# Attention scores of four key tiles, then their values: groups of four instead of two, and the sum of the weights begun on VectorE

## Chip, cores and metric

The kernel runs on one core of a Trainium2 chip. The metric is device time in microseconds (us), the median of several executions; lower is better. TensorE does the matrix products, ScalarE the activations, VectorE and GpSimd elementwise work, and SyncE issues the transfers. The profile calls them PE, ACT, DVE, POOL and SP.

## What is computed

Two graph layers on x of 16 batches, 1024 nodes and 256 channels. The change touches the first one alone, a residual attention layer:

```python
Wg = adj * A_s                      # A_s from tanh of differences of node means
g = relu(einsum('bcn,bnm->bcm', fea, Wg) * para)
q = g as (B, 4 heads, N, 64);  k, v = (x @ kv_w) as (B, 4 heads, N, 64)
attn = softmax(einsum('bhnd,bhmd->bhnm', q, k) * scale, axis=-1)
x = layernorm(x + einsum('bhnm,bhmd->bhnd', attn, v))
```

The second layer (normalised adjacency, two dense layers with batch norms, layer norm) is the same in both kernels.

## The kernel before

Every engine has its program written out by hand, and engines meet at semaphores that count (`wait(pe, s["exp_done"], n)`). `over_batches` runs a body for batch 0, a loop for batches 1 to 14, and the body once more for batch 15. A batch goes through these stages on TensorE.

- `g_product` (L750): eight steps n, each of twelve matmuls over w_hi, w_lo, x_hi, x_lo into `sc_ps`. Step n needs `w_low(n)`, the rest that VectorE leaves after ScalarE's `w_high(n)`. They come from a chain per tile: `distance` and `tanh_half` on ScalarE, `weigh` on VectorE, `w_high` on ScalarE, `w_low` on VectorE, through a ring `scr` of three. In between the last head of the batch before is finished.
- The rest of the keys and the values are projected (`k_piece`, `v_product`), mixed with `max_scores` of head 0: scores of query tile n, of which VectorE takes the row maxima (`maxima`). A transpose (`transpose_maxima`) and a negation (`maxima_row`) turn them into a row that is stored into the query operand `qb`.
- Four heads. For key tile i, `scores` writes 128x1024 scores to one of two buffers of `sc_ps`: part 0 (qa, ka) and part 1 (qb, kb) for each half of the columns, so four matmuls of 512 columns. ScalarE's `exponential` turns a tile into `probs`, a ring of four (PR). `values` multiplies it with v into `pv_ps` in full fp32: two matmul instructions, which the trace records as four matmuls. Maxima of the next head are computed between the scores: 16 halves per head through the two halves of `mx_ps`, so that a max matmul waits until VectorE has reduced the half two before it. `MAX_HALVES` says how many stand ahead of each unit of scores.

A head goes in four pairs of key tiles: scores of pair p, then values of pair p-1. The values of a head's last pair stand in the next head. The denominators need the sum of the eight tiles of weights: GpSimd adds tiles 0 to 6 into `psum` with six `tensor_tensor` (L304), VectorE adds tile 7 (`add_last`, L561), and TensorE sums over partitions with a product by ones (`sum_up`, L841). ScalarE copies that (`den_copy`, L386), TensorE transposes it (`transpose_sums`, L849), VectorE inverts it (`invert_sums`, L567), and after `transpose_back` (L857) of the head itself VectorE adds it to the result (`add_head`, L579). During head 3 the next batch is prepared: x is transposed in two halves, its high parts `xt_high` and `w_high` are copied by ScalarE, `xt_low`, `weigh` and `w_low` run on VectorE, and the first keys are projected (`k_product`). `sum_up` of head 3 stands inside step 1 of the next `g_product`.

Of the kernel before, what the change touches and what calls it, by code (L numbers as in the profile page):

```python
# [8 lines left out]
ALU = mybir.AluOpType  # L9
# [45 lines left out]
def attention_layer(nc, x, adj, para, kv_w, sums, x1):  # L55
# [15 lines left out]
    POOL_ADDS = T - 2  # L71

# [9 lines left out]
    with ExitStack() as ctx:  # L82
# [55 lines left out]
        def other(h):  # L138
# [8 lines left out]
            "ql_done", "qr_done", "max_done", "merged", "row_done", "pool_added", "acc_done", "sum_ready", "rden_done",  # L147
# [97 lines left out]
        def _(pool):  # L245
# [41 lines left out]
            def body(b, last):  # L287
# [8 lines left out]
                for h in range(HEADS):  # L296
                    for k in range(1, POOL_ADDS + 1):
                        done = POOL_ADDS * (4 * b + h) + k - 1
                        if k == 1:
                            wait(pool, s["sum_ready"], 4 * b + h - 1)  # L300
                        else:
                            wait(pool, s["pool_added"], done)
                        wait(pool, s["exp_done"], 32 * b + 8 * h + k + 1)
                        pool.tensor_tensor(psum[:, h % 2, :], probs[:, 0, :] if k == 1 else psum[:, h % 2, :],  # L304
                                           probs[:, k % PR, :], ALU.add).then_inc(s["pool_added"], 1)
# [7 lines left out]
        def _(act):  # L313
# [47 lines left out]
            def exponential(b, h, i):  # L361
# [43 lines left out]
            def prepare(b, h, p):  # L405
# [4 lines left out]
                if (h, p) == (3, 0):  # L410
                    xt_high(b, 0)
                    w_high(b, 0)
# [3 lines left out]
                if (h, p) == (3, 2):  # L416
                    w_high(b, 2)
                    distance(b, 3)
                    tanh_half(b, 3)
                    k_high(b, 0)  # L420
                    k_high(b, 1)

            def body(b, last):
# [32 lines left out]
                for h in range(HEADS):  # L456
                    for p in range(PAIRS):
                        exponential(b, h, 2 * p)
                        exponential(b, h, 2 * p + 1)
                        if before and h == 0 and p < 2:  # L460
                            normalise(b - 1, range(4 * p, 4 * p + 4))
                        if not last:
                            prepare(b + 1, h, p)
                        if h and p == 0:
                            head_copy(b, h - 1)
                        if h and p == SUM_PAIR:
                            den_copy(b, h - 1)
# [24 lines left out]
        def _(dve):  # L492
# [64 lines left out]
            def add_last(b, h):  # L557

                wait(dve, s["exp_done"], 32 * b + 8 * h + 8)
                wait(dve, s["pool_added"], POOL_ADDS * (4 * b + h + 1))  # L560
                nc.vector.tensor_tensor(psum[:, h % 2, :], psum[:, h % 2, :], probs[:, (T - 1) % PR, :], ALU.add)\  # L561
                    .then_inc(s["acc_done"], 1)
# [30 lines left out]
            def body(b, last):  # L593

                before = not isinstance(b, int) or b > 0
                if before:
                    add_last(b - 1, HEADS - 1)
# [19 lines left out]
                maxima(b, 0, range(0, 4))  # L617
                k_low(b, 2)
                maxima(b, 0, range(4, 5))
                k_low(b, 3)  # L620
                maxima(b, 0, range(5, T))
                maxima_row(b, 0)
                maxima(b, 1, range(T))
                maxima_row(b, 1)

                for h in (1, 2):
                    maxima(b, h + 1, range(0, 1))
                    add_last(b, h - 1)
                    maxima(b, h + 1, range(1, 4))
                    maxima(b, h + 1, range(4, 7))  # L630
                    invert_sums(b, h - 1)
                    maxima(b, h + 1, range(7, T))
# [5 lines left out]
                add_last(b, 2)  # L638
                if not last:
                    weigh(b + 1, 1)  # L640
                    xt_low(b + 1, 0)
                    w_low(b + 1, 0)
                    xt_low(b + 1, 1)
                    weigh(b + 1, 2)
                    w_low(b + 1, 1)
                invert_sums(b, 2)
                if not last:
                    w_low(b + 1, 2)
# [3 lines left out]
                add_head(b, 2)  # L652
# [17 lines left out]
            add_last(B - 1, HEADS - 1)  # L670
# [6 lines left out]
        def _(pe):  # L677
# [59 lines left out]
            def g_product(b):  # L737
# [98 lines left out]
            def sum_up(b, h):  # L836

                wait(pe, s["acc_done"], 4 * b + h + 1)
# [21 lines left out]

            def prepare(b, h, p):

                if (h, p) == (3, 0):
                    transpose_x(b, 0)
                if (h, p) == (3, 1):
                    transpose_x(b, 1)
                if (h, p) == (3, 2):
                    k_product(b)

            def body(b, last):  # L870
# [18 lines left out]
                for h in range(HEADS):  # L889
# [3 lines left out]
                    def maxes(p, k):  # L893
                        for j in itertools.islice(halves, MAX_HALVES[h][p][k] if more else 0):
                            max_scores(b, h + 1, j // NH, [j % NH])

                    for p in range(PAIRS):
                        i = 2 * p
# [784 lines left out]
```

## Time and profile before

| | |
|---|---|
| median of three runs | 2901.39 us (2900.33 to 2902.35) |
| the profiled execution | 2902.2 us, its span 2900.2 us |
| TensorE busy | 2735.8 us, 94% |
| VectorE busy | 1982.4 us, 68% |
| ScalarE busy | 1657.1 us, 57% |
| GpSimd busy | 1276.2 us, 44% |
| mean granted TensorE clock | 0.976 |

Busy time of TensorE is modelled, since matmuls overlap: a matmul that lasts 0.39 us starts 0.23 us after the one before it. Distances between starts tell what one costs, and they are used below.

### The profile page before, as it was taken

What the parts mean: (1) busy time and instruction counts of PE and PEld (TensorE: products, weight loads), DVE (VectorE), ACT (ScalarE), POOL (GpSimd) and SP (SyncE); (2) the same over time, 40 slices, a digit from 0 to 9 for tenths busy, and PEclk for the clock granted to TensorE, in tenths of its full rate; (3) what the DMA queues carried; (4) which work ended last, traced back from release to release, by engine and by line L of the source; (5) the groups of instructions that cost most, each with busy time, mean ns of one, the idle gap of its engine ahead of it and who ended that gap; (6) DMA issues with size and microseconds to landing.
All of it is one profiled execution on the core that took longest, in us unless ns stands there. A gap on an engine that the chain in (4) does not pass through costs nothing. (4 is left out here: it accounts for less than half of the span.)

```text
span 2900.2 us, 39341 instructions
## 1 busy us (share of the span) xinstructions
PE 2735.8 (94%) x12436; PEld 1850.9 (64%) x12436; DVE 1982.4 (68%) x2843; ACT 1657.1 (57%) x2146; POOL 1276.2 (44%) x684
## 2 busy tenths in 40 slices
PE   7999999999999999999999999998699999989964
PEld 5565665656656565665656656564588888878854
DVE  6787786877868687786877868685533333338878
ACT  6566575766657666575766657664422222227768
POOL 3755647565475756647575575746200000000015
PEclk9999999999999999999999999999799999999985
DMA  4123222232222223222232222220323222305556
GB/s 138 59 82 104 76 72 73 72 101 84 72 76 77 75 80 99 82 72 67 78 95 89 72 76 72 80 61 27 116 102 116 87 87 91 109 18 197 186 230 256
DMA packets 128223, 276.21 MB, mean 95 GB/s; under 512 B 12208, under 2 KB 62384, under 8 KB 124592
## 3 DMA queue, kind: packets, MB, share of 16 engines
q1 hardware_dynamic: 128176, 275.62, 29.6%
q8 instruction: 25, 0.41, 0.1%
q14 instruction: 22, 0.18, 0.0%
HBM read 178.79 MB, written 62.98 MB: 83 GB/s over the span
## 5 line engine op out<-in xcount | busy, mean ns | idle before, releaser
L304 POOL TENSOR_TENSOR psum<-psum,probs 128x1024 f32<-128x1024 f32 x320 | 783.6, 2449 | 149.9 <-ACT probs L372 130.6
L372 ACT ACTIVATE probs<-sc_ps 128x1024 f32<-128x1024 f32 x512 | 505.6, 1023 | 419.8 <-PE sc_ps L815 367.1
L544 DVE TENSOR_REDUCE mx<-mx_ps 128x1 f32<-128x512 f32 x768 | 521.6, 690 | 318.0 <-PE mx_ps L784 316.2
L831 PE MATMUL pv_ps<-probs,v 128*64 128x512 f32 x2048 | 492.4, 604 | 0.0
L815 PE MATMUL sc_ps<-qa,ka 128*128 128x512 f32 x1024 | 387.2, 404 | 0.0
L815 PE MATMUL sc_ps<-qb,kb 128*128 128x512 f32 x1024 | 381.0, 395 | 0.5
L784 PE MATMUL mx_ps<-ka,qa 128*128 128x512 f32 x768 | 316.8, 423 | 8.7 <-DVE mx L544 3.1
L831 PEld LDWEIGHTS pv_ps<-probs,v 128*64 128x64 f32 x2048 | 125.7, 136 | 224.5 <-issue 194.1
L815 PEld LDWEIGHTS sc_ps<-qa,ka 128*128 128x128 f32 x1024 | 187.8, 188 | 105.5 <-issue 64.1
L1170 DVE TENSOR_TENSOR agg_lo<-ag_ps,agg_hi 128x1024 fp32r<-128x1024 f32 x32 | 39.2, 1225 | 313.5 <-ACT agg_hi L1097 313.4
L784 PEld LDWEIGHTS mx_ps<-ka,qa 128*128 128x128 f32 x768 | 140.1, 187 | 173.2 <-issue 77.9
L512 DVE SCALAR_TENSOR_TENSOR scr<-scr,adj_ring 128x1024 f32<-128x1024 f32 x128 | 223.1, 1743 | 29.2 <-ACT scr L333 29.0
L304 POOL TENSOR_TENSOR psum<-probs 128x1024 f32<-128x1024 f32 x64 | 153.2, 2393 | 198.7 <-ACT probs L372 198.7
L1066 POOL TENSOR_TENSOR rstd<-veps,neg_half_b 128x4 f32<-128x4 f32 x1 | 1.0, 1007 | 517.3 <-DVE veps L1186 517.3
L517 DVE TENSOR_TENSOR w_lo<-scr,w_hi 128x1024 fp32r<-128x1024 f32 x128 | 224.2, 1752 | 5.0 <-ACT w_hi L339 5.0
L815 PEld LDWEIGHTS sc_ps<-qb,kb 128*128 128x128 f32 x1024 | 191.3, 188 | 46.8 <-issue 6.1
L750 PE MATMUL sc_ps<-w_hi,x_hi 128*128 128x512 f32 x512 | 207.3, 405 | 7.0 <-DVE w_lo L517 7.0
L1097 ACT ACTIVATE agg_hi<-ag_ps 128x1024 fp32r<-128x1024 f32 x32 | 32.9, 1029 | 313.1 <-PE ag_ps L1258 300.6
L750 PE MATMUL sc_ps<-w_lo,x_hi 128*128 128x512 f32 x512 | 200.7, 392 | 0.0
L750 PE MATMUL sc_ps<-w_hi,x_lo 128*128 128x512 f32 x512 | 200.3, 391 | 0.0
L284 POOL TENSOR_TENSOR qb<-scr,qa 64x1024 fp32r<-64x1024 f32 x64 | 151.8, 2373 | 93.9 <-ACT scr L354 91.4
L268 POOL TENSOR_TENSOR rstd<-veps,neg_half 128x8 f32<-128x8 f32 x16 | 26.4, 1653 | 370.6 <-DVE veps L52 370.6
(194 smaller groups left out, 5557.6 us busy)
## 6 DMA issues: line engine op xcount, KB each, us to landing
adj_ring<-in_adj_dram SPq DMA_DIRECT2D x128, 512.0 KB, 3.7
pre_scratch<-pre SPq DMA_DIRECT2D x28, 1024.0 KB, 4.5
pre<-pre_scratch SPq DMA_DIRECT2D x28, 1024.0 KB, 4.9
x<-in_x_dram SPq DMA_DIRECT2D x16, 1024.0 KB, 5.6
kb<-ka SPq DMA_DIRECT2D x64, 256.0 KB, 3.3
qa<-qa SPq DMA_DIRECT2D x64, 256.0 KB, 3.1
res<-in_x_dram SPq DMA_DIRECT2D x16, 1024.0 KB, 5.6
x_scratch<-res SPq DMA_DIRECT2D x16, 1024.0 KB, 4.5
```

Source lines behind the costliest of these rows:

```text
L284: pool.tensor_tensor(qb[h][own(h), :], scr[own(h), h // 2, :], qa[h][own(h), :].bitcast(F32), ALU.subtract).then_inc(s["ql_done"], 1)
L304: pool.tensor_tensor(psum[:, h % 2, :], probs[:, 0, :] if k == 1 else psum[:, h % 2, :], probs[:, k % PR, :], ALU.add).then_inc(s["pool_ad ...
L372: nc.scalar.activation(probs[:, i % PR, :], sc_ps[:, t % 2, :], ACT.Exp, scale=SCALE)\
L512: nc.vector.scalar_tensor_tensor(d, d, -1.0, adj_ring[:, n % AR, :], ALU.add, ALU.mult)\
L517: nc.vector.tensor_tensor(w_lo[:, n % WR, :], scr[:, n % DR, :], w_hi[:, n % WR, :].bitcast(F32), ALU.subtract).then_inc(s["wlo_done"], 1)
L544: nc.vector.tensor_reduce(mx2[:, nh, n:n + 1], mx_ps[:, nh, :], AX.X, ALU.max)\
L750: ins = nc.tensor.matmul(sc_ps[:, c, cols], lhsT, rhs, start=n == 0 and k == 0, stop=n == T - 1 and k == 2)
L784: nc.tensor.matmul(out, qa[h][rows, n * P:(n + 1) * P], ka[h][rows, nh * BANK:(nh + 1) * BANK], start=True, stop=True).then_inc(s["mx_read ...
L815: ins = nc.tensor.matmul(sc_ps[:, t % 2, cols], k[:, keys], q[:, cols], start=part == 0, stop=part == 1)
L831: ins = nc.tensor.matmul(pv_ps[nh * HD:(nh + 1) * HD, h % 2, :], v[:, i, h * HD:(h + 1) * HD], probs[:, i % PR, nh * BANK:(nh + 1) * BANK] ...
L1097: nc.scalar.activation(agg_hi[:, :, j * BANK:(j + 1) * BANK], ag_ps[:, j, :, :], ACT.Copy)\
L1170: nc.vector.tensor_tensor(agg_lo[:, :, cols], ag_ps[:, j, :, :], agg_hi[:, :, cols].bitcast(F32), ALU.subtract)\
```

## The change

TensorE takes scores of four key tiles and then the values of the same four, twice per head, so a head ends with its own values. `MAX_HALVES` is a new table: eight halves of maxima in either group, one ahead of each unit of two score matmuls, two or three ahead of the first and none ahead of the last. `sum_up` of the head before stands ahead of the first group's values, `transpose_sums` after its second value tile, `transpose_back` ahead of the second group's values. VectorE now adds tiles 0 and 1 (`add_first`), and GpSimd adds tiles 2 to 7, six operations as before. The waits of `exponential` are adapted. In `g_product` `sum_up` moves from the middle to the end of step 1, and waits for GpSimd's last add. `k_low(2)` and `k_low(3)` move behind all maxima of head 0, and VectorE's and ScalarE's preparation steps of the next batch take another order.

```diff
-    MAX_HALVES = [[[0, 1, 1], [2, 1, 1, 1, 1], [2, 1, 1, 1, 1], [1, 1, 0, 0, 0]]] + \
-        2 * [[[0, 1, 1, 1, 1], [1, 1, 1, 1, 0], [2, 1, 1, 1, 1], [1, 1, 0, 0, 0]]]
-    SUM_PAIR, DEN_PAIR, BACK_PAIR = 1, 2, 3
+    MAX_HALVES = [[[3, 1, 1, 1, 1, 1], [2, 1, 1, 1, 1, 1, 1, 0]]] + 2 * [[[2, 1, 1, 1, 1, 1, 1, 0]] * 2]
+    GT = 4
...
-                    for k in range(1, POOL_ADDS + 1):
+                    for k in range(2, T):
+                        wait(pool, s["pool_added"], POOL_ADDS * (4 * b + h) + k - 2)
+                        if k == 2:
+                            wait(pool, s["first_added"], 4 * b + h + 1)
                         wait(pool, s["exp_done"], 32 * b + 8 * h + k + 1)
...
-                if i < PR - 1:
-                    wait(act, s["pool_added"], POOL_ADDS * (4 * b + h - 1) + i + PR)
-                elif i == PR - 1:
-                    wait(act, s["acc_done"], 4 * b + h)
+                if i < PR:
+                    wait(act, s["pool_added"], POOL_ADDS * (4 * b + h - 1) + i + PR - 1)
+                elif i < PR + 2:
+                    wait(act, s["first_added"], 4 * b + h + 1)
                 else:
-                    wait(act, s["pool_added"], POOL_ADDS * (4 * b + h) + max(1, i - PR))
+                    wait(act, s["pool_added"], POOL_ADDS * (4 * b + h) + i - PR - 1)
...
-            def add_last(b, h):
-
-                wait(dve, s["exp_done"], 32 * b + 8 * h + 8)
-                wait(dve, s["pool_added"], POOL_ADDS * (4 * b + h + 1))
+            def add_first(b, h):
+                wait(dve, s["exp_done"], 32 * b + 8 * h + 2)
+                wait(dve, s["sum_ready"], 4 * b + h - 1)
+                nc.vector.tensor_tensor(psum[:, h % 2, :], probs[:, 0, :], probs[:, 1, :], ALU.add)\
+                    .then_inc(s["first_added"], 1)
...
-                        if before and n == 1 and c == 0:
-                            sum_up(b - 1, HEADS - 1)
                     ins.then_inc(s["g_step"], 1)
+                    if before and n == 1:
+                        sum_up(b - 1, HEADS - 1)
...
-                wait(pe, s["acc_done"], 4 * b + h + 1)
+                wait(pe, s["pool_added"], POOL_ADDS * (4 * b + h + 1))
...
+                    for g in range(T // GT):
+                        group = range(GT * g, GT * (g + 1))
+                        units = [(n, (0, 1), [nh]) for n in group for nh in range(NH)]
+                        if g == 0 and h == 0:
+                            units[0:2 * NH] = [(n, [1], range(NH)) for n in (0, 1)]
+                        elif g == 0:
+                            units[0:NH] = [(0, [part], range(NH)) for part in (0, 1)]
+                        if (h, g) == (3, 0) and not last:
+                            transpose_x(b + 1, 0)
                         for k, (n, parts, part_halves) in enumerate(units):
-                            maxes(p, k)
+                            maxes(g, k)
                             scores(b, h, n, parts, part_halves)
+                            if (h, g, k) == (3, 1, 2 * NH - 1) and not last:
+                                k_product(b + 1)
+                        if (h, g) == (3, 0) and not last:
+                            transpose_x(b + 1, 1)
+                        if more and g == 1:
+                            transpose_maxima(b, h + 1)
+                        if h and g == 0:
+                            sum_up(b, h - 1)
+                        if h and g == 1:
+                            transpose_back(b, h - 1)
+                        for i in group:
+                            if h and i == 2:
+                                transpose_sums(b, h - 1)
+                            values(b, h, i)
```

On TensorE, at the end of head 1 of a batch, before: the last pair's scores (L815) with the last two max matmuls (L784), the transpose of the maxima (L793), the turn back of head 0 (L857), the values (L831) of tiles 4 and 5, and then head 2's scores.

```order
L784 MATMUL mx_ps<-ka,qa 128x512
L815 MATMUL sc_ps<-qa,ka 128x512
L815 MATMUL sc_ps<-qb,kb 128x512
L815 MATMUL sc_ps<-qa,ka 128x512
L815 MATMUL sc_ps<-qb,kb 128x512
L815 MATMUL sc_ps<-qa,ka 128x512
L815 MATMUL sc_ps<-qb,kb 128x512
L793 MATMUL mx_ps<-ident,mxs 8x128
L857 MATMUL pv_ps<-ident,heads_t 128x128 x4
L831 MATMUL pv_ps<-probs,v 64x512 x4
L815 MATMUL sc_ps<-qa,ka 128x512 x2
```

And the same place in the changed kernel (scores are L810 now, maxima L779, their transpose L788, the turn back L852, values L826):

```order
L779 MATMUL mx_ps<-ka,qa 128x512
L810 MATMUL sc_ps<-qa,ka 128x512
L810 MATMUL sc_ps<-qb,kb 128x512
L810 MATMUL sc_ps<-qa,ka 128x512
L810 MATMUL sc_ps<-qb,kb 128x512
L788 MATMUL mx_ps<-ident,mxs 8x128
L852 MATMUL pv_ps<-ident,heads_t 128x128 x4
L826 MATMUL pv_ps<-probs,v 64x512 x8
L779 MATMUL mx_ps<-ka,qa 128x512 x2
```

Between the last max matmul and the transpose that needs its reduction there stood six score matmuls and now stand four; four value tiles follow instead of two, and the next head opens with two max matmuls.

On VectorE, during head 3 of a batch, before: `weigh` is L512, `add_last` L561, `xt_low` L504, `w_low` L517, `invert_sums` L567.

```order
L512 SCALAR_TENSOR_TENSOR scr<-scr,adj_ring 128x1024
L561 TENSOR_TENSOR psum<-psum,probs 128x1024
L512 SCALAR_TENSOR_TENSOR scr<-scr,adj_ring 128x1024
L504 TENSOR_TENSOR xT_lo<-mx_ps,xT_hi 128x2x512
L517 TENSOR_TENSOR w_lo<-scr,w_hi 128x1024
L504 TENSOR_TENSOR xT_lo<-mx_ps,xT_hi 128x2x512
L512 SCALAR_TENSOR_TENSOR scr<-scr,adj_ring 128x1024
L517 TENSOR_TENSOR w_lo<-scr,w_hi 128x1024
L567 RECIPROCAL rden<-pv_ps 128x2x4
```

The same place in the changed kernel, where `add_first` is L560 and the inversion L566:

```order
L512 SCALAR_TENSOR_TENSOR scr<-scr,adj_ring 128x1024
L504 TENSOR_TENSOR xT_lo<-mx_ps,xT_hi 128x2x512
L512 SCALAR_TENSOR_TENSOR scr<-scr,adj_ring 128x1024
L517 TENSOR_TENSOR w_lo<-scr,w_hi 128x1024
L560 TENSOR_TENSOR psum<-probs 128x1024
L566 RECIPROCAL rden<-pv_ps 128x2x4
L504 TENSOR_TENSOR xT_lo<-mx_ps,xT_hi 128x2x512
```

GpSimd's six adds of head 3 can start only after L560, which stands behind `w_low` of tile 0; before, they needed two exponentials and no operation of VectorE.

## Rows read from the trace of the kernel before

**Rows 1.** One batch: us; busy PE, PEld, DVE, ACT, POOL; clock; DMA share, GB/s

```profile
650.20:774.80 124.60, 122.13 (x567) 75.52 (x565) 95.68 (x143) 80.75 (x102) 74.58 (x31) 1.00 0.27 81
```

**Rows 2.** Timeline of PE, head 1: start us, us, what, count

```profile
712.20 0.40 PE L784 MATMUL mx_ps<-ka,qa 128*128 128x512 f32 x1
712.53 1.94 PE L831 MATMUL pv_ps<-probs,v 128*64 128x512 f32 x8
714.40 0.50 PE L784 MATMUL mx_ps<-ka,qa 128*128 128x512 f32 x1
714.73 0.39 PE L815 MATMUL sc_ps<-qa,ka 128*128 128x512 f32 x1
714.96 0.40 PE L815 MATMUL sc_ps<-qb,kb 128*128 128x512 f32 x1
...
720.62 0.40 PE L815 MATMUL sc_ps<-qb,kb 128*128 128x512 f32 x1
721.10 0.50 PE L784 MATMUL mx_ps<-ka,qa 128*128 128x512 f32 x1
721.44 0.40 PE L815 MATMUL sc_ps<-qa,ka 128*128 128x512 f32 x1
```

**Rows 3.** Timeline of PE, head 3 and the next `g_product`

```profile
751.67 1.20 PE L815 MATMUL sc_ps<-qa,ka 128*128 128x512 f32 x4
...
771.19 3.65 PE L831 MATMUL pv_ps<-probs,v 128*64 128x512 f32 x16
774.78 0.50 PE L750 MATMUL sc_ps<-w_hi,x_hi 128*128 128x512 f32 x1
...
780.22 0.64 PE L841 MATMUL pv_ps<-psum,ones_a 128*32 128x256 f32 x8 [1.06 <-DVE psum L561]
```

**Rows 4.** Timeline of DVE, head 1

```profile
720.36 4.07 DVE L544 TENSOR_REDUCE mx<-mx_ps 128x1 f32<-128x512 f32 x6 [2.64 <-PE mx_ps L784]
...
727.67 0.17 DVE L548 TENSOR_REDUCE mxs<-mx 128x8 f32<-128x16 f32 x1
```

**Rows 5.** Timeline of PE, stretch before and at the start of head 0

```profile
687.01 0.73 PE L784 MATMUL sc_ps<-ka,qa 64*128 64x512 f32 x2 [0.81 <-DVE mxs L539]
...
690.81 1.08 PE L815 MATMUL sc_ps<-qa,ka 128*128 128x512 f32 x4
...
697.54 1.08 PE L831 MATMUL pv_ps<-probs,v 128*64 128x512 f32 x4
```

**Rows 6.** Timeline of ACT, same place

```profile
691.01 1.03 ACT L358 ACTIVATE v<-mx_ps 128x1024 f32<-128x1024 f32 x1 [2.16 <-PE mx_ps L681]
```

**Rows 7.** Timeline of ACT, head 3 and the next `g_product`

```profile
753.44 1.94 ACT L372 ACTIVATE probs<-sc_ps 128x1024 f32<-128x1024 f32 x2 [0.84 <-PE sc_ps L815]
755.26 1.03 ACT L316 ACTIVATE xT_hi<-mx_ps 128x1024 fp32r<-128x1024 f32 x1
...
757.12 0.61 ACT L380 ACTIVATE heads_t<-pv_ps 128x512 f32<-128x512 f32 x1
...
780.92 0.38 ACT L386 ACTIVATE heads_t<-pv_ps 128x256 f32<-128x256 f32 x1 [2.03 <-PE pv_ps L841]
```

**Rows 8.** Timeline of POOL, head 3

```profile
761.40 2.40 POOL L304 TENSOR_TENSOR psum<-psum,probs 128x1024 f32<-128x1024 f32 x1 [0.16 <-POOL psum L304]
764.24 2.91 POOL L304 TENSOR_TENSOR psum<-psum,probs 128x1024 f32<-128x1024 f32 x1 [0.44 <-ACT probs L372]
```

**Rows 9.** Timeline of DVE, head 3 and the next `g_product`

```profile
761.80 3.08 DVE L512 SCALAR_TENSOR_TENSOR scr<-scr,adj_ring 128x1024 f32<-128x1024 f32 x1
764.80 3.43 DVE L517 TENSOR_TENSOR w_lo<-scr,w_hi 128x1024 fp32r<-128x1024 f32 x1
...
778.95 1.22 DVE L561 TENSOR_TENSOR psum<-psum,probs 128x1024 f32<-128x1024 f32 x1
```

**Rows 10.** Timeline of POOL, last batch's last head

```profile
2003.74 12.17 POOL L304 TENSOR_TENSOR psum<-psum,probs 128x1024 f32<-128x1024 f32 x5 [0.15 <-ACT probs L372]
```

**Rows 11.** Timeline of PE, the end of the attention layer

```profile
2017.29 0.64 PE L841 MATMUL pv_ps<-psum,ones_a 128*32 128x256 f32 x8 [1.19 <-DVE psum L561]
```

More of the change, by code:

```diff
@@ L457, in body @@
                     for p in range(PAIRS):
+                        if not last and (h, p) == (3, 0):
+                            xt_high(b + 1, 0)
                         exponential(b, h, 2 * p)
@@ L461, in body @@
                             normalise(b - 1, range(4 * p, 4 * p + 4))
+                        if h and p == 0:
+                            head_copy(b, h - 1)
+                        if h and p == 1:
+                            den_copy(b, h - 1)
                         if not last:
                             prepare(b + 1, h, p)
[L464 to L467, printed above, removed]
             x_high(0, range(T))
@@ L595, in body @@
                 before = not isinstance(b, int) or b > 0
-                if before:
-                    add_last(b - 1, HEADS - 1)
                 weigh(b, 4)
@@ L616, in body @@
                 q_times_para(b, 1)
-                maxima(b, 0, range(0, 4))
+                maxima(b, 0, range(T))
+                maxima_row(b, 0)
                 k_low(b, 2)
-                maxima(b, 0, range(4, 5))
                 k_low(b, 3)
-                maxima(b, 0, range(5, T))
-                maxima_row(b, 0)
-                maxima(b, 1, range(T))
+                maxima(b, 1, FIRST_TILES)
+                add_first(b, 0)
+                maxima(b, 1, LAST_TILES)
                 maxima_row(b, 1)
                 for h in (1, 2):
[L627 to L630, printed above, removed]
+                    maxima(b, h + 1, FIRST_TILES)
+                    add_first(b, h)
                     invert_sums(b, h - 1)
-                    maxima(b, h + 1, range(7, T))
+                    maxima(b, h + 1, LAST_TILES)
                     maxima_row(b, h + 1)
@@ L636, in body @@
                         weigh(b + 1, 0)
-                add_last(b, 2)
                 if not last:
+                    xt_low(b + 1, 0)
                     weigh(b + 1, 1)
-                    xt_low(b + 1, 0)
                     w_low(b + 1, 0)
+                add_first(b, 3)
+                invert_sums(b, 2)
+                if not last:
                     xt_low(b + 1, 1)
@@ L645, in body @@
                     w_low(b + 1, 1)
-                invert_sums(b, 2)
+                    w_low(b + 1, 2)
+                add_head(b, 2)
                 if not last:
-                    w_low(b + 1, 2)
                     weigh(b + 1, 3)
@@ L651, in body @@
                     k_low(b + 1, 1)
-                add_head(b, 2)
             xt_low(0, 0)
@@ L904, in body @@
                         for k, (n, parts, part_halves) in enumerate(units):
-                            maxes(p, k)
+                            maxes(g, k)
                             scores(b, h, n, parts, part_halves)
-                        maxes(p, len(units))
-                        if h and p == DEN_PAIR:
-                            transpose_sums(b, h - 1)
-                        if more and p == PAIRS - 1:
+                            if (h, g, k) == (3, 1, 2 * NH - 1) and not last:
+                                k_product(b + 1)
@@ L911, in body @@
+                        if (h, g) == (3, 0) and not last:
+                            transpose_x(b + 1, 1)
+                        if more and g == 1:
                             transpose_maxima(b, h + 1)
-                        if h and p == BACK_PAIR:
+                        if h and g == 0:
+                            sum_up(b, h - 1)
+                        if h and g == 1:
                             transpose_back(b, h - 1)
-                        if not last:
-                            prepare(b + 1, h, p)
@@ L916, in body @@
-                        if h and p == SUM_PAIR:
-                            sum_up(b, h - 1)
-                        if p:
-                            values(b, h, i - 2)
-                            values(b, h, i - 1)
-                        elif h:
-                            values(b, h - 1, T - 2)
-                            values(b, h - 1, T - 1)
-                values(b, HEADS - 1, T - 2)
-                values(b, HEADS - 1, T - 1)
+                        for i in group:
+                            if h and i == 2:
+                                transpose_sums(b, h - 1)
+                            values(b, h, i)
```

35 lines of the change are left out of this document (7 added, 28 removed).

## The prediction

> **What bounds the kernel now.** I read the windows of one batch first. A batch takes 124.60 us at full clock, and TensorE is busy for 122.13 of it [rows 1]; no other engine comes near. Sixteen such batches are about 2000 of the 2900 us, and the change touches nothing after them. So I read the timeline of TensorE by starts: what counts is the distance from one start to the next, and where it is longer than the pitch.
>
> The pitch of a 512-column matmul of scores or maxima is 0.23 (714.73 to 714.96) [rows 2]. Values of two key tiles take 1.87 from their first start to the next score-side start (712.53 to 714.40); values of four take 3.59 (771.19 to 774.78) [rows 2, 3]. Around them, the last max matmul is followed after 0.33 instead of 0.23, and so is the first one after the values (714.40 to 714.73) [rows 2]. A value tile alone is then worth (3.59 - 1.87) / 2 = 0.86, and each run of values pays 0.15 inside and 0.10 at either end: 0.35 per run, whatever its length.
>
> There is a second kind of loss. At 720.62 a score matmul starts and the max matmul behind it only at 721.10, 0.25 beyond the pitch, and the one after that at 0.34 instead of 0.23 [rows 2]. VectorE's row ahead of it explains it: its reductions started at 720.36 and six took 4.07, so 0.69 each, the first ended at 721.05 [rows 4]. The third max matmul of a run that opens with two of them waits for the first reduction. Price: 0.35 each time. Further on in such a run a unit (one max, two scores) takes 3 x 0.23 = 0.69 and a reduction takes 0.69: they keep step, with about 0.25 of slack.
>
> **The change part by part, per batch.**
>
> Runs of values: before there are 15 (four per head, except that head 3's last two are one), now eight. Seven runs less: 7 x 0.35 = 2.45 gained. The rows that show it are of this kernel, so I take it in full.
>
> Openings with two max matmuls: heads 1 and 2 had one such stall each and now have two, since both groups open with two. 2 x 0.35 = 0.70 lost. Head 0's second group keeps its one.
>
> Head 0's first group: from 690.81 to 697.54 TensorE does 16 score and 8 max matmuls, 24 x 0.23 = 5.57 and 0.10 at the end, so 1.06 is waiting [rows 5]. Now three max matmuls stand ahead of the second scores. The first waits for ScalarE's copy of v, which ends at 692.04 [rows 6] against 691.73 for the fourth score matmul's end of pitch, 0.31; the third waits for a reduction, about 0.85; then tile 2 waits for the exponential of tile 0, which starts some 1.1 later than before, 0.45. That is 1.6 to 1.7, so 0.6 lost.
>
> The transposes of the maxima: the last max matmul starts at T, its result is there at T + 0.40, the reduction takes 0.69, the merge 0.17 [rows 4], and with 0.03 to 0.05 at each handover the transpose can start at T + 1.38. Six score matmuls used to cover this (1.61). Now four do, and TensorE is there at T + 1.15. 0.23 three times, perhaps with a restart of 0.10: 0.75 lost.
>
> `transpose_sums` inside the values instead of between scores and values: no row shows it there. Free at best, one more run's overhead of 0.35 at worst; fp32 transposes ahead of values cost no switch in the rows, so I take 0.05, three times: 0.15 lost.
>
> Head 3 has no maxima to stretch its scores. Four matmuls of a tile take 0.93, an exponential takes 0.97 of a pair's 1.94 [rows 7]; and `xt_high` (1.03) now stands ahead of the first. Tile 0 is complete 0.93 after the transposes, `xt_high` has just ended, the exponential ends 1.0 later, and tile 2 could start 0.93 after tile 0: about 0.4 of wait and 0.10 of restart. 0.5 lost. Tile 3 and the values find theirs done.
>
> `k_low(2)` and `k_low(3)` leave the maxima of head 0: the max matmul that waited 0.81 [rows 5] finds its reduction done, but the following `v_product` still waits for ScalarE's copy, so only 0.3 is gained. Behind the maxima the two `k_low` fall into the wait for the stored row.
>
> Sum so far: -2.45 + 0.70 + 0.6 + 0.75 + 0.15 + 0.5 - 0.3 = -0.05 per batch. What the merged runs give, the waits take.
>
> The stage that decides is `g_product`. Before, `sum_up` started at 780.22, 5.44 after the stage's start, and TensorE had idled for 1.06, over 1.2 with the restart, for `add_last`, which VectorE started at 778.95 behind `add_head` [rows 3, 9]. Now it stands at the end of step 1, which TensorE reaches 24 x 0.23 + 0.1 = 5.65 after the start, and it waits for GpSimd's last add. When is that? GpSimd starts head 3's adds only after `add_first(3)`. On ScalarE `xt_high`, two exponentials, the head copy (0.61) and a `w_high` of about 1.05 [rows 7] end some 5.4 into head 3; then VectorE does `w_low` (1.22) and `add_first` (1.22, as the add of rows 9): 7.9. Head 3 itself takes 21.1: from 751.67 to 774.78 are 23.11, less 2.07 for the two value tiles of head 2 that it carried (2 x 0.86 + 0.35), and by the sum above this stays [rows 3]. So GpSimd has 21.1 + 5.65 - 7.9 = 18.9 for six adds. Alone they take 2.40 and a gap of 0.16 each, 15.2. But VectorE's `weigh` and `w_low` read two SBUF operands and take turns with GpSimd: GpSimd's add ended at 763.80 and `weigh` at 764.88, 1.08 later; the next add ended at 767.15, 2.27 after that, and `w_low` at 768.23, again 1.08 later [rows 8, 9]. So each VectorE operation of this kind adds about 0.8 to GpSimd's chain. Four of them (two `weigh`, two `w_low`) fall in: 15.2 + 3.3 = 18.5. `sum_up` finds its sum with 0.4 to spare.
>
> Then TensorE gains 1.2 in this stage, but ScalarE's `den_copy`, which follows `sum_up` and precedes the remaining `distance`, `tanh_half` and `w_high`, starts at 5.65 + 0.7 = 6.4 instead of 780.92 - 774.78 = 6.14 after the start [rows 3, 7]. That chain runs on through VectorE's statistics to the product of q by para, which before followed TensorE by under half a microsecond. So the gain is cut to what that chain allows: 0.45 of slack it had, less 0.25 of delay, and the wait behind q: 0.4 gained, between 0.2 and 0.7.
>
> Once, at the end: GpSimd's five adds behind its first one took 12.17 from 2003.74 [rows 10], so six take 14.6. The last chain now starts after two exponentials and `add_first`, at some 2004.05, and ends without `add_last`. `sum_up` comes at about 2018.7 instead of 2017.29 [rows 11]: 1.4 lost.
>
> Total: 16 x -0.05 + 15 x -0.4 + 1.4 = -5.4 against the profiled execution's 2902.2 us. The median of the runs is 0.8 lower than that, so 2896.0 us.
>
> **The rivals.**
>
> (a) Waits smaller than I make them. Of the 2.55 of new waits and transposes in heads, each rests on a handful of hundredths; if half goes, 1.3 per batch is gained, 20 us: 2876. For it speaks that a stall early in a group delays TensorE and gives VectorE the time, so that the later one may be shorter. Against it, the stall of 0.35 stands in the trace in each of heads 0 to 2 at exactly this opening. 2 in 10.
>
> (b) On the other side: `sum_up` waits for GpSimd. My margin is 0.4 us out of 18.5, and a fifth operation, `weigh(4)`, wants to start within 0.3 us of GpSimd's last add. If VectorE comes first, or `add_first(3)` is late, the add ends 1.1 to 1.3 later, `sum_up` 0.9 later, and the chain behind `den_copy` with it: 15 x 0.9 = 13.5, 2909.5. It decides from a delay of 0.4 in `add_first(3)`. Before, this add chain ended before the stage even began, so the trace has no row against it. 3 in 10, with the smaller delays.
>
> The Trainium skill (SBUF — State Buffer) calls the port pair that the two engines share an exclusive lock which whoever starts first holds for its whole instruction. By that, a blocked VectorE operation would run its full length of 1.22 after GpSimd's end instead of the 1.08 of the rows, 0.14 more for each of four turns, and the margin of 0.4 would be gone: 2898 and up, the side of (b).
>
> (c) Everything as computed but the 0.4 of `g_product` not realised, because the chain through ScalarE is bound as before: 2902. That is part of my forecast's own range, 2889 to 2903, which has 5 in 10.
>
> **How the numbers follow.** Less than 0.2% (5.8 us) can't be told from no change. Faster by more needs under 2895.6: (a), and somewhat under half of the forecast's own case, 0.42. Slower by more needs over 2907.2: most of (b), 0.25. The rest 0.33. The range reaches into (a) and over (b): 2878 to 2912.
>
> **What would show it.** In the changed trace: eight runs of values per batch; max matmuls at 0.35 beyond the pitch twice in heads 1 and 2; the transpose of maxima waiting 0.2 for VectorE three times; head 3's scores waiting for ScalarE; `sum_up` of head 3 starting 5.7 after `g_product` with no wait (forecast) or waiting for GpSimd (b). I am wrong if heads 1 and 2 don't take as long as before, if transposes inside values cost a run's overhead, or if GpSimd is late in the heads too.

## The result and the profile after

| | before | changed |
|---|---|---|
| median | 2902.28 us (six runs, 2900.33 to 2903.39) | 2912.51 us (six runs, 2910.97 to 2913.85) |
| ratio | | 1.0034, 95% interval 1.0023 to 1.0046 |
| span of the profiled execution | 2900.2 us | 2910.4 us |
| one batch, from a `g_product` to the next, mean of the fourteen from batch 1 on | 124.58 us | 124.97 us |

The changed kernel is slower by 0.34%, 16 us above the forecast and just outside its range. The forecast was a small gain, and the sign is wrong. The ratios here and below leave out two executions at a lower granted clock, one of the kernel e3_open_with_one below (3443.12 us, clock 0.744) and one of the kernel before (3120.28 us, 0.836).

The windows of one batch of the changed kernel show where not to look: TensorE's busy time is the same to 0.04 us (122.13 before [rows 1]), so the loss lies in how its work is spaced.

```profile
652.40:777.40 125.00, 122.17 (x566) 75.60 (x564) 93.96 (x143) 80.58 (x103) 77.36 (x32) 1.00 0.26 80
```

The timeline of PE, changed kernel, shows a piece of head 1 (scores are L810 now, maxima L779, values L826, `sum_up` L836, `transpose_sums` L844, the transposes of maxima L788):

```profile
719.17 0.40 PE L810 MATMUL sc_ps<-qb,kb 128*128 128x512 f32 x1
719.50 0.64 PE L836 MATMUL pv_ps<-psum,ones_a 128*32 128x256 f32 x8
720.07 1.94 PE L826 MATMUL pv_ps<-probs,v 128*64 128x512 f32 x8
721.93 0.44 PE L844 MATMUL pv_ps<-ident,heads_t 128*128 128x128 f32 x2
722.30 1.94 PE L826 MATMUL pv_ps<-probs,v 128*64 128x512 f32 x8
724.17 0.74 PE L779 MATMUL mx_ps<-ka,qa 128*128 128x512 f32 x2
724.74 0.39 PE L810 MATMUL sc_ps<-qa,ka 128*128 128x512 f32 x1
724.97 0.40 PE L810 MATMUL sc_ps<-qb,kb 128*128 128x512 f32 x1
725.46 0.50 PE L779 MATMUL mx_ps<-ka,qa 128*128 128x512 f32 x1
...
729.98 0.40 PE L810 MATMUL sc_ps<-qb,kb 128*128 128x512 f32 x1
730.43 0.27 PE L788 MATMUL mx_ps<-ident,mxs 128*8 128x128 f32 x1
```

Two runs of two tiles stand where one of four was forecast: 1.86 to the transposes, 0.37 for them, 1.87 for the rest, 4.10 together. A whole run takes 3.59 [rows 3], so the transposes cost 0.51 here. At their old place they cost less. Timeline of PE, kernel before, head 1:

```profile
723.29 0.40 PE L784 MATMUL mx_ps<-ka,qa 128*128 128x512 f32 x1
723.53 0.38 PE L849 MATMUL pv_ps<-ident,heads_t 128*128 128x128 f32 x2
723.84 1.94 PE L831 MATMUL pv_ps<-probs,v 128*64 128x512 f32 x8
```

From the max matmul to the values it takes 0.55, of which 0.33 would pass without transposes (712.20 to 712.53 [rows 2]): they cost 0.22.

In the changed kernel's rows above, the opening with two max matmuls stalls as before (725.46 is 0.26 beyond the pitch), and `transpose_maxima` starts 0.22 beyond it. No matmul here waits for an exponential or for `den_copy`.

The timeline of PE and of POOL, changed kernel, at the end of step 1 of `g_product`, which started at 777.41:

```profile
783.08 0.64 PE L836 MATMUL pv_ps<-psum,ones_a 128*32 128x256 f32 x8
```

```profile
764.07 2.37 POOL L302 TENSOR_TENSOR psum<-psum,probs 128x1024 f32<-128x1024 f32 x1 [4.05 <-DVE psum L560]
766.60 3.18 POOL L302 TENSOR_TENSOR psum<-psum,probs 128x1024 f32<-128x1024 f32 x1 [0.16 <-POOL psum L302]
...
776.62 3.19 POOL L302 TENSOR_TENSOR psum<-psum,probs 128x1024 f32<-128x1024 f32 x1 [0.16 <-POOL psum L302]
779.97 2.40 POOL L302 TENSOR_TENSOR psum<-psum,probs 128x1024 f32<-128x1024 f32 x1 [0.16 <-POOL psum L302]
```

`sum_up` starts 5.67 after the stage's start with no wait, where it used to wait 1.06 [rows 3]. GpSimd's last add ended 4.96 after that start; four of the six adds took 3.2 instead of 2.4, the turns with VectorE.

In the last batch the same row looks otherwise:

```profile
2026.41 0.68 PE L836 MATMUL pv_ps<-psum,ones_a 128*32 128x256 f32 x8 [3.69 <-POOL psum L302]
```

```profile
2010.01 4.80 POOL L302 TENSOR_TENSOR psum<-psum,probs 128x1024 f32<-128x1024 f32 x2 [2.02 <-ACT probs L370]
2016.68 9.68 POOL L302 TENSOR_TENSOR psum<-psum,probs 128x1024 f32<-128x1024 f32 x4 [1.87 <-ACT probs L370]
```

Here GpSimd idled for 1.87 until the exponential of tile 4, the first of the second group.

### The profile page after: what moved, and what is told of

It reads as the page before. It is cut to its first block and busy times, and to the rows that moved or that the text cites. A ratio compares the mean times of both kernels' runs of the same rounds, so it can differ in the third digit from the quotient of the medians.

```text
span 2910.4 us, 39454 instructions
## 1 busy us (share of the span) xinstructions
PE 2736.0 (94%) x12436; PEld 1852.0 (64%) x12436; DVE 1957.6 (67%) x2843; ACT 1653.8 (57%) x2146; POOL 1317.2 (45%) x684
## 5 line engine op out<-in xcount | busy, mean ns | idle before, releaser
L302 POOL TENSOR_TENSOR psum<-psum,probs 128x1024 f32<-128x1024 f32 x384 | 977.9, 2547 | 414.2 <-ACT probs L370 220.8
L370 ACT ACTIVATE probs<-sc_ps 128x1024 f32<-128x1024 f32 x512 | 513.3, 1026 | 499.8 <-PE sc_ps L810 492.1
L826 PE MATMUL pv_ps<-probs,v 128*64 128x512 f32 x2048 | 478.3, 601 | 0.0
L810 PE MATMUL sc_ps<-qa,ka 128*128 128x512 f32 x1024 | 393.6, 400 | 10.0 <-ACT probs L370 10.0
L810 PE MATMUL sc_ps<-qb,kb 128*128 128x512 f32 x1024 | 390.1, 394 | 0.0
L779 PE MATMUL mx_ps<-ka,qa 128*128 128x512 f32 x768 | 306.8, 420 | 20.2 <-DVE mx L544 8.8
L826 PEld LDWEIGHTS pv_ps<-probs,v 128*64 128x64 f32 x2048 | 131.4, 136 | 235.3 <-issue 209.3
L779 PEld LDWEIGHTS mx_ps<-ka,qa 128*128 128x128 f32 x768 | 136.1, 187 | 161.2 <-issue 75.9
L810 PEld LDWEIGHTS sc_ps<-qa,ka 128*128 128x128 f32 x1024 | 190.0, 188 | 71.9 <-ACT probs L370 26.4
L512 DVE SCALAR_TENSOR_TENSOR scr<-scr,adj_ring 128x1024 f32<-128x1024 f32 x128 | 191.5, 1496 | 57.2 <-ACT scr L331 38.3
L517 DVE TENSOR_TENSOR w_lo<-scr,w_hi 128x1024 fp32r<-128x1024 f32 x128 | 220.3, 1722 | 12.0 <-ACT w_hi L337 11.2
L810 PEld LDWEIGHTS sc_ps<-qb,kb 128*128 128x128 f32 x1024 | 191.8, 188 | 38.2
L1241 PE MATMUL ag_ps<-a_hi,x_hi 128*128 128x512 f32 x480 | 186.7, 389 | 0.0
L1241 PE MATMUL ag_ps<-a_hi,x_lo 128*128 128x512 f32 x480 | 186.7, 389 | 0.0
```

Of the source, the lines that this page charges most:

```text
L302: pool.tensor_tensor(psum[:, h % 2, :], psum[:, h % 2, :], probs[:, k % PR, :], ALU.add)\
L370: nc.scalar.activation(probs[:, i % PR, :], sc_ps[:, t % 2, :], ACT.Exp, scale=SCALE)\
L512: nc.vector.scalar_tensor_tensor(d, d, -1.0, adj_ring[:, n % AR, :], ALU.add, ALU.mult)\
L517: nc.vector.tensor_tensor(w_lo[:, n % WR, :], scr[:, n % DR, :], w_hi[:, n % WR, :].bitcast(F32), ALU.subtract).then_inc(s["wlo_done"], 1)
L779: nc.tensor.matmul(out, qa[h][rows, n * P:(n + 1) * P], ka[h][rows, nh * BANK:(nh + 1) * BANK], start=True, stop=True).then_inc(s["mx_read ...
L810: ins = nc.tensor.matmul(sc_ps[:, t % 2, cols], k[:, keys], q[:, cols], start=part == 0, stop=part == 1)
```

## The experiments

The theory after reading the traces (A): heads 1 to 3 lose to the place of `transpose_sums`, which splits the run of values; the other terms are as forecast. Every kernel below was timed against the kernel before; the batch period is the mean distance between the first `g_product` matmuls of batches 1 to 15 in each trace. e1 to e4, e8 and e9 start from the changed kernel; e5, e7 and e10 start from the kernel before.

| kernel | median us | ratio to before, 95% interval | batch us |
|---|---|---|---|
| e1_sums_behind | 2895.93 | 0.9974 (0.9963 to 0.9986) | 123.94 |
| e2_sums_in_scores | 2917.92 | 1.0049 (1.0031 to 1.0067) | 125.24 |
| e3_open_with_one | 2902.23 | 0.9995 (0.9985 to 1.0005) | 124.25 |
| e4_x_between | 2915.53 | 1.0040 (1.0025 to 1.0055) | 125.17 |
| e5_klow_alone | 2896.69 | 0.9976 (0.9967 to 0.9986) | 124.17 |
| e7_sums_klow_pairs | 2896.55 | 0.9978 (0.9968 to 0.9987) | 124.08 |
| e10_pairs_add_later | 2880.68 | 0.9925 (0.9908 to 0.9942) | 123.04 |
| e8_behind_one_back | 2877.07 | 0.9911 (0.9894 to 0.9927) | 122.74 |
| e9_head0 | 2861.65 | 0.9858 (0.9841 to 0.9874) | 121.81 |

### Where transpose_sums stands

```diff
                         for i in group:
-                            if h and i == 2:
-                                transpose_sums(b, h - 1)
                             values(b, h, i)
+                        if h and g == 0:
+                            transpose_sums(b, h - 1)
```

> The changed kernel with transpose_sums behind the fourth value tile of a head's first group instead of inside the four. Theory A, that these transposes split a run of values in two and so cost TensorE a run's overhead: the first group's values and transposes take 3.9 us instead of 4.10 in heads 1 to 3, a batch 0.6 less than 124.96, the kernel 9 to 10 us less than the changed kernel, some 2903. Rival B, that the transposes wait there for ScalarE's copy or cost the same anywhere next to values: under 0.1 per head, the kernel within 3 us of the changed one.

Measured: 1.03 less per batch, 16.6 us less than the changed kernel, more than theory A asked for. The timeline of PE of e1_sums_behind, same place:

```profile
715.63 3.65 PE L826 MATMUL pv_ps<-probs,v 128*64 128x512 f32 x16
719.21 0.44 PE L844 MATMUL pv_ps<-ident,heads_t 128*128 128x128 f32 x2
719.41 0.71 PE L779 MATMUL mx_ps<-ka,qa 128*128 128x512 f32 x2
```

The run takes 3.58 to the transposes and these take 0.20 to the next max matmul: 3.78 against 4.10. Theory A holds, rival B falls. The 0.34 per head that come back (1.03 / 3) are this 0.32, within a few hundredths. The expectation of 0.2 per head was too small, because it set 3.9 for the new place. Against the place in the kernel before (0.22) the split costs 0.51 - 0.22 = 0.29 per head, of which the forecast had 0.05; behind the values the transposes cost about 0.2, no more than at the old place.

The next kernel puts these transposes of heads 1 and 2 among the second group's scores, and VectorE's inversion among that group's reductions:

```diff
+                    maxima(b, h + 1, range(GT, GT + 2))
                     invert_sums(b, h - 1)
-                    maxima(b, h + 1, LAST_TILES)
+                    maxima(b, h + 1, range(GT + 2, T))
...
+                            if h in (1, 2) and (g, k) == (1, 3):
+                                transpose_sums(b, h - 1)
...
-                            if h and i == 2:
+                            if h == 3 and i == 2:
```

> The changed kernel with transpose_sums of heads 1 and 2 behind the fourth unit of the second group's scores, and VectorE's inversion after four of that group's halves; head 3 as changed. Theory A: transposes among score matmuls cost their 0.23 and no switch, the values are one run of 3.59, so a head loses 0.25 to 0.3 against 21.29, a batch 0.55, the kernel 9 us: 2903.5. Rival C, that the order on VectorE matters more, since the reductions of the second group now stand behind an inversion: TensorE waits 0.2 for a reduction after it, and the gain is under 0.1 per head.

Measured: slower than the changed kernel by 0.27 per batch. The values are one run of 3.59 as expected, but the second group of scores and maxima takes 6.92 instead of 6.26. Timelines of PE and DVE of e2_sums_in_scores:

```profile
729.16 0.38 PE L845 MATMUL pv_ps<-ident,heads_t 128*128 128x128 f32 x2
729.29 0.48 PE L780 MATMUL mx_ps<-ka,qa 128*128 128x512 f32 x1
...
730.42 0.50 PE L780 MATMUL mx_ps<-ka,qa 128*128 128x512 f32 x1 [0.18 <-DVE mx L544]
```

```profile
729.58 0.21 DVE L566 RECIPROCAL rden<-pv_ps 128x8 f32<-128x8 f32 x1 [0.68 <-PE pv_ps L845]
729.70 2.65 DVE L544 TENSOR_REDUCE mx<-mx_ps 128x1 f32<-128x512 f32 x4
```

The transposes themselves cost as much there as before (0.13 to the next start and 0.08 at the one after it), yet VectorE idles 0.68 for them in front of its inversion, and the reductions behind it are late for TensorE: of the 0.66 that the group takes longer, 0.21 are the transposes and 0.45 waiting, for an inversion of 0.2. Rival C was right: an operation put among reductions that keep step with TensorE costs more than its own time.

### The opening of a group

```diff
-        2 * [[[2, 1, 1, 1, 1, 1, 1, 0]] * 2]
+        2 * [[[1] * 8, [2, 1, 1, 1, 1, 1, 1, 0]]]
```

> The changed kernel with the first groups of heads 1 and 2 opening with one max matmul and one ahead of each of the eight units, so [1] * 8 in place of [2, 1, 1, 1, 1, 1, 1, 0]. Theory A, the third max matmul waits for the first reduction when a group opens with two: 0.35 per head is gained, 0.7 per batch, 11 us: 2901. Rival D, the wait only moves, since TensorE and VectorE are tied to each other over the whole group and the last reduction ends when it did: under 0.1 per head, 2911.

Measured: 0.72 less per batch, 10.3 us less than the changed kernel. In the timeline of PE the max matmuls of such a group stand at the pitch throughout:

```profile
710.12 0.50 PE L779 MATMUL mx_ps<-ka,qa 128*128 128x512 f32 x1
710.45 0.63 PE L810 MATMUL sc_ps<-qa,ka 128*128 128x512 f32 x2
710.92 0.40 PE L779 MATMUL mx_ps<-ka,qa 128*128 128x512 f32 x1
711.16 0.62 PE L810 MATMUL sc_ps<-qb,kb 128*128 128x512 f32 x2
```

The price of 0.35 per opening is shown, and rival D falls.

### Head 3's wait for its first exponential

```diff
-                        if (h, g) == (3, 0) and not last:
-                            transpose_x(b + 1, 0)
...
+                            if (h, g, k) == (3, 0, 2 * NH - 1) and not last:
+                                transpose_x(b + 1, 0)
...
-                        if (h, g) == (3, 0) and not last:
-                            transpose_x(b + 1, 1)
...
                             sum_up(b, h - 1)
+                        if (h, g) == (3, 0) and not last:
+                            transpose_x(b + 1, 1)
```

On ScalarE `xt_high` of the first half goes behind the first two exponentials.

> The changed kernel with the first half of the next batch's x transposed between the scores of tiles 1 and 2 of head 3, not ahead of tile 0, the second half behind sum_up, and xt_high behind the first two exponentials. Theory A, head 3 loses 0.53 to the exponential of tile 0 and 0.10 to a switch from values to transposes: the transposes fill the wait, and a batch takes 0.5 to 0.6 less, the kernel 8 us less, 2904.5. Rival E: the copies of x come later, xt_low and the second transposes with them, TensorE waits as long at the second half, and GpSimd's chain starts later, so that sum_up waits: no gain or slower, up to 2915.

Measured: 0.20 more per batch than the changed kernel. The wait for the exponential is gone, but `transpose_x` now stands between `sum_up` and values and pays on both sides, so the way from head 3's start to its first values shrinks only from 6.69 to 6.52. And then, at the end of step 1 of `g_product` (timelines of PE and POOL of e4_x_between):

```profile
783.98 0.64 PE L836 MATMUL pv_ps<-psum,ones_a 128*32 128x256 f32 x8 [0.36 <-POOL psum L302]
```

```profile
781.54 2.39 POOL L302 TENSOR_TENSOR psum<-psum,probs 128x1024 f32<-128x1024 f32 x1 [0.16 <-POOL psum L302]
```

GpSimd ends 6.04 after the stage's start instead of 4.96. Rival E was right. The mechanism of the forecast's rival (b) is shown as well, with its margin: the adds started 1.1 later against the stage, the changed kernel had 0.71 to spare (5.67 - 4.96), and `sum_up` waited for the rest, 0.36.

### The parts of the change without the groups

```diff
-                maxima(b, 0, range(0, 4))
-                k_low(b, 2)
-                maxima(b, 0, range(4, 5))
-                k_low(b, 3)
-                maxima(b, 0, range(5, T))
+                maxima(b, 0, range(T))
                 maxima_row(b, 0)
+                k_low(b, 2)
+                k_low(b, 3)
```

> The kernel before with one part of the change: k_low(2) and k_low(3) behind all maxima of head 0. Theory A: TensorE's wait of 0.81 for the reduction goes, ScalarE's copy of v keeps half of it, a batch gains 0.3 to 0.4: 6 us, 2896. Rival: the two operations now delay the first reductions of head 1, and nothing is left: 2902.

Measured: 0.41 less per batch, as theory A says; the matmul that waits for the copy of v, behind the maxima, waits 0.46.

To this, e7 adds the turned sums: `add_first`, GpSimd's tiles 2 to 7, `sum_up` waiting for `pool_added`, with key tiles still in pairs and `sum_up` in the middle of step 1.

```diff
                 if not last:
                     weigh(b + 1, 1)
+                add_first(b, 3)
+                if not last:
                     xt_low(b + 1, 0)
                     w_low(b + 1, 0)
```

> The kernel before, still in pairs of key tiles, with two parts of the change: k_low moved, and the sums turned (VectorE adds tiles 0 and 1 of a head, GpSimd tiles 2 to 7; sum_up where it was). Theory A: sum_up of head 3 no longer waits for VectorE, which gives back 0.4 to 0.5 of its 1.2 because ScalarE's chain behind it stays; with k_low a batch takes 123.75, the kernel 2888 to 2889. That is the change without its groups of four, so the groups themselves cost 1.2 us a batch. Rival F: the turned sums only pay with the groups, because GpSimd's adds come too late or take turns with VectorE, and sum_up waits in heads too: 2896 or more.

Measured: 124.08 per batch, no better than e5. `g_product` to the first key piece takes 23.43 instead of 24.59, and the 1.16 is kept up to head 3. There TensorE loses 0.98 at the second `transpose_x` (timelines of PE and DVE of e7_sums_klow_pairs):

```profile
754.84 0.39 PE L809 MATMUL sc_ps<-qb,kb 128*128 128x512 f32 x1
756.04 1.09 PE L691 MATMUL mx_ps<-ident,x 128*128 128x128 f32 x8 [0.82 <-DVE xT_lo L502]
```

```profile
753.64 1.21 DVE L558 TENSOR_TENSOR psum<-probs 128x1024 f32<-128x1024 f32 x1
754.78 1.21 DVE L502 TENSOR_TENSOR xT_lo<-mx_ps,xT_hi 128x1024 fp32r<-128x1024 f32 x1
```

Neither theory had this: it was my place for `add_first(3)`, ahead of `xt_low(0)`. e10 puts it behind `w_low(0)`, as the changed kernel has it.

```diff
                 if not last:
                     weigh(b + 1, 1)
-                add_first(b, 3)
-                if not last:
                     xt_low(b + 1, 0)
                     w_low(b + 1, 0)
+                add_first(b, 3)
+                if not last:
```

> As e7_sums_klow_pairs, the change without its groups of four, with add_first(3) behind xt_low and w_low of the next batch's first half, where the changed kernel has it. In e7 TensorE waited 1.0 for xt_low(0), which stood behind add_first and a weigh that took turns with GpSimd, and lost there what sum_up gave back (1.18). Theory A: that wait goes, and GpSimd's last add still ends before sum_up is due, 4.3 after the start of g_product: a batch takes 123.1, the kernel 2881, so the groups as changed cost 1.9 per batch. Rival F, turned sums don't pay in pairs: GpSimd is now late at sum_up by what was saved, a batch stays at 124.0, 2896.

Measured: 123.04, 2880.68 us, as theory A says. The timeline of PE of e10_pairs_add_later has `sum_up` on time, 4.31 after the stage's start:

```profile
771.80 0.64 PE L835 MATMUL pv_ps<-psum,ones_a 128*32 128x256 f32 x8
```

It is just on time, by the timeline of POOL, since GpSimd's last add ends at 771.72:

```profile
769.32 2.40 POOL L302 TENSOR_TENSOR psum<-psum,probs 128x1024 f32<-128x1024 f32 x1 [0.16 <-POOL psum L302]
```

So `k_low` moved and the sums turned, without groups of four, are a gain of 0.75%, and the groups, as they are built, cost 1.93 us per batch on top of it. About 1.3 of that lie in the four heads. The rest, 0.67, lies before head 0, where the changed kernel's `sum_up` comes later; its sum is ready only 4.96 after the stage's start, so the place at 4.31 would have made it wait.

### The orders put together

Here e1 and e3 together, and `transpose_back` ahead of `transpose_maxima`:

```diff
-                        if more and g == 1:
-                            transpose_maxima(b, h + 1)
+                        if h and g == 1:
+                            transpose_back(b, h - 1)
+                        if more and g == 1:
+                            transpose_maxima(b, h + 1)
```

> The changed kernel with three orders of TensorE changed: transpose_sums behind the values, first groups of heads 1 and 2 opening with one max matmul, and transpose_back ahead of transpose_maxima. Theory A: 1.03 and 0.70 add up, and transpose_back fills the 0.23 that transpose_maxima waits for in heads 1 and 2; a batch takes 124.97 - 1.03 - 0.7 - 0.45 = 122.8, the kernel 2877. Rival D: the orders work on the same slack, the sum is less than the parts: 123.3 or more, 2885.

Measured: 122.74 and 2877.07 us; the parts add up. Head 1 now takes 20.37 (702.98 to 723.35) where it took 21.07 before (709.55 to 730.62): 0.70 less, the price of two runs, which had been read from rows and not tried. The turn back fills the wait (timeline of PE of e8_behind_one_back):

```profile
718.89 0.40 PE L810 MATMUL sc_ps<-qb,kb 128*128 128x512 f32 x1
719.12 0.60 PE L852 MATMUL pv_ps<-ident,heads_t 128*128 128x128 f32 x4
719.56 0.27 PE L788 MATMUL mx_ps<-ident,mxs 128*8 128x128 f32 x1
```

Then, on top of e8, head 0's first group, with one more entry in the table for maxima behind the last unit:

```diff
-    MAX_HALVES = [[[3, 1, 1, 1, 1, 1], [2, 1, 1, 1, 1, 1, 1, 0]]] + 2 * [[[1] * 8, [2, 1, 1, 1, 1, 1, 1, 0]]]
+    MAX_HALVES = [[[0, 1, 2, 1, 1, 2, 1], [2, 1, 1, 1, 1, 1, 1, 0, 0]]] + 2 * [[[1] * 8 + [0], [2, 1, 1, 1, 1, 1, 1, 0, 0]]]
...
+                        if more:
+                            maxes(g, len(units))
```

> As e8_behind_one_back, and the maxima of head 1 in head 0's first group spread as 0, 1, 2, 1, 1, 2 ahead of its six units and 1 behind them, instead of 3, 1, 1, 1, 1, 1. Theory A: the waits of 0.45 for the copy of v and 0.7 for the first reduction shrink to some 0.5 together, a batch gains 0.5, 8 us: 2869. Rival: the row that the second part of the scores needs is not stored yet, TensorE waits for it instead, and the gain is under 0.2 per batch.

Measured: 121.81, 0.93 less per batch, 15.4 us less: more than expected. The changed kernel's timeline of PE at this place, and then that of e9_head0:

```profile
692.15 1.08 PE L810 MATMUL sc_ps<-qa,ka 128*128 128x512 f32 x4
693.51 0.70 PE L779 MATMUL mx_ps<-ka,qa 128*128 128x512 f32 x2 [0.29 <-ACT v L356]
694.76 0.50 PE L779 MATMUL mx_ps<-ka,qa 128*128 128x512 f32 x1 [0.55 <-DVE mx L544]
...
697.01 0.50 PE L810 MATMUL sc_ps<-qa,ka 128*128 128x512 f32 x1 [0.35 <-ACT probs L370]
...
699.75 0.65 PE L826 MATMUL pv_ps<-probs,v 128*64 128x512 f32 x2
```

```profile
676.42 1.08 PE L810 MATMUL sc_ps<-qa,ka 128*128 128x512 f32 x4
677.54 0.70 PE L810 MATMUL sc_ps<-qb,kb 128*128 128x512 f32 x2
...
683.09 1.50 PE L826 MATMUL pv_ps<-probs,v 128*64 128x512 f32 x5
```

From the first score matmul to the values it takes 7.60 in the changed kernel (699.75 - 692.15) and 6.67 in e9 (683.09 - 676.42). The wait for the exponential, which I had left out of the expectation, goes as well: the second part of tile 0's scores starts 1.12 after the group's start (677.54 - 676.42), where the three max matmuls and their two waits held it back until 2.95 after it (695.10 - 692.15).

## Why the prediction was wrong

One batch by stages, from the first starts in both traces (650.22 to 774.78 before, 652.44 to 777.41 changed). The forecast column adds up the prediction's own terms; two value tiles (1.72) moved from head 3's time into head 0's. So head 0 was to change by 1.72 - 0.35 + 0.6 + 0.25 and head 3 by -1.72 - 2 x 0.35 + 0.5 + 0.05.

| stage | before | changed | difference | forecast | missed by |
|---|---|---|---|---|---|
| `g_product` to head 0 | 40.59 | 39.71 | -0.88 | -0.70 | -0.18 |
| head 0 | 18.74 | 21.23 | +2.49 | +2.22 | +0.27 |
| head 1 | 21.07 | 21.28 | +0.21 | -0.05 | +0.26 |
| head 2 | 21.05 | 21.29 | +0.24 | -0.05 | +0.29 |
| head 3 | 23.11 | 21.46 | -1.65 | -1.87 | +0.22 |
| together | 124.56 | 124.97 | +0.41 | -0.45 | +0.86 |

**`transpose_sums` inside the values** is the step that failed. I took 0.05 per head between bounds of nothing and 0.35, on the ground that fp32 transposes ahead of values cost no switch. That says nothing of transposes behind values: here the values after them start a new run. The prediction had named this as a sign of being wrong. They cost 0.51 inside the run against 0.22 at the old place, so 0.29 per head instead of 0.05, and e1 gets 0.34 per head back by moving them behind the run. That is 0.24 per head more than the term, 0.72 per batch of the 0.77 by which heads 1 to 3 missed together.

**Runs of values.** "Now eight" is false by the changed kernel's own trace: heads 1 to 3 have three runs each, since `transpose_sums` splits one, so there are eleven. This is the same error, and its cost is in the 0.29. The price of a run, 0.35, was right; where the runs were whole they took 3.59, and in e8 two runs fewer give 0.70.

**Openings** 0.70: right (e3: 0.72). **Transposes of the maxima** 0.23 each: right in size (0.22); no restart followed it. With `transpose_back` ahead they wait for nothing (e8).

**Head 0**: forecast a loss of 0.6, measured 0.87 (7.60 against 6.73 [rows 5]). The waits were the three named. The one for the copy of v was 0.45 beyond the pitch instead of 0.31, the one for the exponential 0.52 instead of 0.45, each with a restart of about 0.1 that the forecast had left out; the one for the reduction was 0.82 with its restart, where 0.85 was forecast.

**Head 3**: the wait for the exponential came as forecast. This is the timeline of PE, changed kernel:

```profile
755.95 1.09 PE L692 MATMUL mx_ps<-ident,x 128*128 128x128 f32 x8
756.79 0.70 PE L810 MATMUL sc_ps<-qa,ka 128*128 128x512 f32 x2
...
758.49 0.39 PE L810 MATMUL sc_ps<-qb,kb 128*128 128x512 f32 x1
759.15 0.50 PE L810 MATMUL sc_ps<-qa,ka 128*128 128x512 f32 x1 [0.28 <-ACT probs L370]
```

0.43 beyond the pitch and 0.11 at the restart. Head 3 took 21.46 where the prediction said 21.1; its own terms give 21.24, and the transposes of the sums are the rest.

**`k_low`** 0.3: measured 0.41 alone (e5). **`g_product`** 0.4: the first max matmul stands 25.56 after the stage's start instead of 26.01, 0.45 less. GpSimd's chain ended 4.96 after the start, forecast 5.25, and its parts fit too: it began 8.12 into head 3 (forecast 7.9), took 18.3 (18.5), and four turns fell in. Why only 0.45 was gained, e10 suggests: with `sum_up` at 4.31 instead of 5.67 it is 1.16. The longer hold that rival (b) considered, a full 1.22 behind GpSimd's end, does not show: the 75 long VectorE operations of this kind in the changed trace all ended 1.08 or 1.09 after an add.

**The end**: forecast 1.4 lost, measured 3.1 (124.28 us from the last batch's `g_product` to `sum_up`, 121.20 before [rows 11]). I counted six adds back to back and overlooked that exponentials now come in two bursts, so that GpSimd must wait 1.87 for the second; back to back there would have been 0.16.

Together, the span moved by +10.2 and the forecast was -5.4, 15.6 apart. The fifteen periods up to the last `g_product` took 6.0 more and were forecast 6.4 shorter (15 x 0.05 + 14 x 0.4), 12.4 apart: `transpose_sums` is 10.8 of it, head 0's first group 4.1, and 2.6 more than forecast were gained before head 0. The last batch up to its `sum_up` took 3.1 more where the terms give 0.95 (1.4 - 0.05 - 0.4): 2.1 apart, most of it GpSimd's wait. The stretch behind that `sum_up`, in which both kernels do the same work, took 883.99 instead of 882.91; this last 1.1 stays open.

Rival (b) did not happen. It was to set in at a delay of 0.4; the margin was 0.71, and e4 shows that 1.1 brings it about. Rival (a) fell too: none of the new waits was only half as long as forecast. Rival (c), the gain of `g_product` not realised, falls by the 0.45.

## What to carry to other kernels

When runs of one kind of matmul are merged to save switches, list everything that stands inside the new run: a short transpose in the middle takes back most of the merge (0.29 of 0.35 here), while the same transpose behind the run costs no more than it did between scores and values. Where TensorE and VectorE keep step through a double buffer, open with one matmul per unit instead of two, and put nothing between the reductions. Once a merge is priced by rows, price the neighbours of each moved instruction on both sides, and take no row of one order as the price of another: this kernel went from 1.0034 to 0.9858 of before by order alone.

## What the hardware showed

- Two fp32 transposes of 128 columns added about the same to TensorE's time in three places: 0.21 among score and max matmuls (e2), 0.22 between a max matmul and values (kernel before), 0.19 between values and the next max matmul (e1). Inside a run of values they add 0.51 (changed kernel): 0.37 for them, and 0.14 because the two halves take 1.86 and 1.87 instead of 3.59.
- GpSimd's adds and VectorE's operations with two SBUF operands alternate one by one behind head 3's first add, in every batch that prepares another: 3.17 to 3.19 for an add that takes 2.37 to 2.40 alone, and the VectorE operation ends 1.08 after the add, although it takes 1.22 alone.
